# Layer tables split early on GpSimd, the first weight chunk in two column ranges, and x of the first pair loaded tile by tile

**Profiler page.** One profiled execution on the slowest core, in us unless ns is written; L12 is line 12 of the kernel. 1 busy time (PEld: TensorE's weight loads), 2 busy tenths in 40 slices (PEclk: granted clock), 3 DMA queues, 4 the chain that ended last, 5 costly groups with the idle time before them and its releaser, 6 DMA issues.

```text
span 95.5 us, 1684 instructions
## 1 busy us (share of the span) xinstructions
PE 86.6 (91%) x582; PEld 82.5 (86%) x582; DVE 54.9 (57%) x171; ACT 38.4 (40%) x104; POOL 19.1 (20%) x48
## 2 busy tenths in 40 slices
PE   5999779999899199999699999999999999989980
PEld 5799669999899099999499999999999999979960
DVE  4870169499597512116938826837826849644730
ACT  4902196553837400424335235154235155232440
POOL 7214000000793970721200020300020200000000
PEclk9999999999999999999999999999999999999997
DMA  2979999944009999400000841102000202000205
GB/s 33 372 228 359 413 394 260 330 161 127 11 5 164 105 121 108 148 7 0 3 3 0 185 151 51 59 0 110 0 0 33 83 0 110 0 0 0 110 27 193
DMA packets 6475, 10.66 MB, mean 112 GB/s; under 512 B 691, under 2 KB 3507, under 8 KB 6468
## 3 DMA queue, kind: packets, MB, share of 16 engines
q1 hardware_dynamic: 6466, 10.57, 40.1%
q10 hardware_dynamic: 2, 0.00, 0.0%
HBM read 7.44 MB, written 2.10 MB: 100 GB/s over the span
## 4 chain that ended last, share of the span: by engine, by line
PE 66%; DVE 13%; DMA 6%; SPq 4%; ACT 3%; issue 3%; DVEq 0%
PE acc L371 40%; PE layer L371 7%; PE layer L441 7%; DMA cat_w_n<-in_cat_w_dram 6%; PE bank_x_u L371 3%; DVE cat_w_s L804 2%; PE layer L363 2%; ACT cat_w_s L648 2%; DVE m_f L829 2%; SPq L221 2%; PE acc L508 2%; PE bank_gated L371 1%; DVE gated L845 1%; SPq L228 1%; DVE lora_b_s L804 1%
## 5 line engine op out<-in xcount | busy, mean ns | idle before, releaser
L371 PE MATMUL acc<-m_b,x_t 128*128 128x408 f32 x84 | 17.9, 355 | 2.0 <-issue 2.0
L371 PEld LDWEIGHTS acc<-m_b,x_t 128*128 128x128 f32 x84 | 15.0, 188 | 2.4 <-issue 2.4
L371 PE MATMUL acc<-cat_w_s 128*128 128x392 f32 (+1 forms) x96 | 15.4, 313 | 0.7 <-DVE cat_w_s L804 0.7
L371 PEld LDWEIGHTS acc<-cat_w_s 128*128 128x128 f32 x96 | 14.6, 188 | 0.9 <-DVE cat_w_s L804 0.9
L371 PE MATMUL acc<-m_a,x_t 128*128 128x256 f32 x84 | 12.2, 285 | 0.0
L371 PEld LDWEIGHTS acc<-m_a,x_t 128*128 128x128 f32 x84 | 11.1, 189 | 0.1
L441 PE MATMUL layer<-m,x_t 128*128 128x168 f32 x64 | 10.3, 307 | 0.7 <-issue 0.7
L441 PEld LDWEIGHTS layer<-m,x_t 128*128 128x128 f32 x64 | 9.3, 190 | 1.0 <-issue 0.9
L319 POOL CAST m_b<-lora_g 128x64 fp32r<-128x64 f32 x8 | 2.4, 298 | 31.0 <-PE acc L371 31.0
L648 ACT ACTIVATE x_t<-x_f 128x512 fp32r<-128x512 f32 x8 | 5.1, 633 | 6.7 <-DVE x_f L857 6.3
L804 DVE TENSOR_TENSOR cat_w_s<-cat_w_n,cat_w_s 128x904 fp32r<-128x904 f32 (+1 forms) x5 | 5.4, 1121 | 3.3 <-ACT cat_w_s L648 3.3
(11 more groups left out here) (107 smaller groups left out, 149.1 us busy)
## 6 DMA issues: line engine op xcount, KB each, us to landing
x_t<-in_x_turned_dram SPq DMA_DIRECT2D x4, 512.0 KB, 5.5
cat_w_n<-in_cat_w_dram SPq DMA_DIRECT2D x4, 452.0 KB, 7.2
out_dram<-y SPq DMA_DIRECT2D x7, 256.0 KB, 2.0
w_cat_n<-in_w_cat_dram SPq DMA_DIRECT2D x4, 340.5 KB, 3.8
g_stack<-g SPq DMA_DIRECT2D x3, 324.0 KB
lora_a_g<-in_lora_a_dram SPq DMA_DIRECT2D x8, 64.0 KB, 2.1
cat_w_n<-in_cat_w_dram SPq DMA_DIRECT2D x1, 512.0 KB, 8.3
lora_g<-in_lora_dram SPq DMA_DIRECT2D x8, 64.0 KB, 3.1
```

What stands on the lines that cost most here:

```text
L371: last = pe.matmul(dst, left[a], right[b], start=start and n == 0, stop=stop and n == 2, skip_group_check=True)
```

**Starting point.**

| | us |
|---|---|
| median of 3 runs (97.91, 99.09, 99.43) | 99.09 |
| the profiled execution's own time | 97.89 |
| its span in the profile | 95.5 |
| TensorE busy | 86.6 (91%) |
| VectorE busy | 54.9 (57%) |
| ScalarE busy | 38.4 (40%) |
| GpSimd busy | 19.1 (20%) |
| SyncE issues the eight gathers of the layer-1 adapters | 11.66 to 15.62 |
| SyncE issues the load of the expert tables, which lands 4.7 us later | 15.66 |

**Task.**

```python
# layer 0: condition product, then a top-1 mixture of 8 rank-16 experts
c0 = x @ W0.T + bias0 + 0.5 * (x @ loraA0[label0]) @ loraB0.T
s0 = c0 @ route0.T                      # 8 scores a row
g0 = onehot(argmax(s0)) * max(s0)
x1 = x + sum_e ((g0[e] * (c0 @ A0[e].T)) @ B0[e].T)
# layer 1: condition product, then a top-2 mixture plus a base product
c1 = x1 @ W1 + (x1 @ loraA1[label1]) @ loraB1[label1]
p  = softmax(c1 @ router1.T); g1 = top-2 of p, scaled to sum 1
out = x1 + c1 @ Wbase.T + b_base + 2 * sum_e ((g1[e] * (c1 @ A1[e].T)) @ B1[e])
```

**Change tried.** The load of x for the first pair is issued as two loads, one for each tile, on two semaphores, and the first weight chunk as two loads: its columns 392 to 904 behind the first tile of x, and columns 0 to 392 behind the second. ScalarE, VectorE and TensorE handle the two column ranges of that chunk one after the other. On GpSimd, the first two tiles' adapter columns are placed first, and both expert tables are then split there (high and low), in place of ScalarE's two copies and VectorE's one operation. On TensorE the first batch's side product is split after two chunks where it was split after three, a base product of the first pair moves ahead of two transposes, and in the last pair one chunk moves ahead of an adapter product. VectorE runs the second tile's first gate ahead of two sums. The core of the diff:

```diff
     NFIRST = NCAT + HB
+    FIRST_COLS = [((NB, NFIRST), (0, NB))] + [((0, NFIRST),)] * (KC - 1)
+    FIRST_SPLITS = [len(FIRST_COLS[0]) + k for k in range(KC)]
     assert S == P and ER == P and BR == P and D == 4 * P
...
+        exp_b1_n = exp_b_n[:, 1, :]
...
 
-            def load_cat1_w1(k):
-                sp.dma_start(cat1_w1_n[:, k, 0:NFIRST], cat1_w1[:, k, 0:NFIRST]).then_inc(cat1_w1_in[k], 16)
+            def load_first(k, n):
+                a, b = FIRST_COLS[k][n]
+                sp.dma_start(cat1_w1_n[:, k, a:b], cat1_w1[:, k, a:b]).then_inc(cat1_w1_in[k][n], 16)
 
...
                 gather_a0(b, named0[b])
-            load_x(0)
-            load_cat1_w1(0)
+            x0 = x_turned[0].rearrange("p c s t -> s p c t")
+            sp.dma_start(x_t[0][:, :, 0, :], x0[0]).then_inc(x_loaded[0], 16)
+            load_first(0, 0)
+            sp.dma_start(x_t[0][:, :, 1, :], x0[1]).then_inc(x0_rest_in, 16)
+            load_first(0, 1)
             for k in range(1, KC):
-                load_cat1_w1(k)
+                load_first(k, 0)
             sp.dma_start(cat1_w1_n[:, :, NFIRST:NW], cat1_w1[:, :, NFIRST:NW]).then_inc(w1_rest_in, 16)
             _, named1 = nc.values_load_multi_w_load_instructions(
...
             place_a0(1, 1)
+            pool.wait_ge(lora1_gathered, 16 * B)
+            place_a1(0, 0)
+            place_a1(1, 1)
+            pool.wait_ge(exp_b_in, 16)
+            exp_b0 = [e[:, :, :].rearrange("p c n -> p (c n)") for e in exp_b0_s]
+            pool.tensor_copy(exp_b0[HIGH], exp_b_n[:, 0, :]).then_inc(exp_b0_high, 1)
             pool.wait_ge(exp_b0_high, 1)
-            low(exp_b0_s[LOW][:, :, :].rearrange("p c n -> p (c n)"), exp_b_n[:, 0, :],
-                exp_b0_s[HIGH][:, :, :].rearrange("p c n -> p (c n)")).then_inc(exp_b0_low, 1)
+            low(exp_b0[LOW], exp_b_n[:, 0, :], exp_b0[HIGH]).then_inc(exp_b0_low, 1)
+            pool.tensor_scalar(exp_b1_n, exp_b_n[:, 1, :], SCALE_FFN1, None, ALU.mult).then_inc(exp_b1_scaled, 1)
+            pool.wait_ge(exp_b1_scaled, 1)
+            pool.tensor_copy(exp_b1_s[HIGH][:, :], exp_b1_n).then_inc(exp_b1_high, 1)
+            pool.wait_ge(exp_b1_high, 1)
+            low(exp_b1_s[LOW][:, :], exp_b1_n, exp_b1_s[HIGH][:, :]).then_inc(exp_b1_low, 1)
             for c in range(FIRST):
                 low_m1(c, 0)
                 low_m1(c, 1)
             low_m1(2, 0)
-            pool.wait_ge(lora1_gathered, 16 * B)
-            place_a1(0, 0)
-            place_a1(1, 1)
             low_m1(2, 1)
             place_next_a0(1)
...
 
-                pe.wait_ge(cat1_w1_low, k + 1)
+                if k == 0:
+                    for n in (1, 0):
+                        pe.wait_ge(cat1_w1_low, 2 - n)
+                        for c in range(FIRST):
+                            multiply_w1(c, n, range(1))
+                    return
+                pe.wait_ge(cat1_w1_low, FIRST_SPLITS[k])
                 for c in range(FIRST):
                     multiply_w1(c, 0, range(k, k + 1))
...
                     pe.wait_ge(x_loaded[q % 2], 16 * (q // 2 + 1))
+                elif q == 0:
+                    pe.wait_ge(x0_rest_in, 16)
                 pe.wait_ge(a0_placed, t + 1)
...
             multiply_lora_b1(1)
-            pe.wait_ge(cat1_w1_low, KC + 1)
+            pe.wait_ge(cat1_w1_low, FIRST_SPLITS[-1] + 1)
             multiply_w1(2, 0, range(KC // 2))
...
             pe.wait_ge(*low_of(F_M1[2][0]))
-            side1(0, 0, range(KC - 1))
+            side1(0, 0, range(KC // 2))
             multiply_w1(3, 0)
...
                 score0(q, 0)
-                side1(p, 0, range(KC) if p > 0 else range(KC - 1, KC))
+                side1(p, 0, range(KC) if p > 0 else late)
                 if p > 0:
...
                 turn_u1(p, 1)
+                if p == 0:
+                    base1(p, 1, early)
...
                 adapt_base1(p, 0)
                 ffn1(p, 0)
                 adapt_side1(p, 1)
                 if q < PAIRS - 1:
-                    base1(p, 1, early)
+                    if p > 0:
+                        base1(p, 1, early)
                     ffn0(q)
                     base1(p, 1, late)
...
             turn_u1(p, 0)
-            side1(p, 1, range(1, KC // 2))
+            side1(p, 1, range(1, KC - 1))
             adapt_side1(p, 0)
-            side1(p, 1, late)
+            side1(p, 1, range(KC - 1, KC))
             ffn1(p - 1, 1)
             base1(p, 0, early)
...
             def high_first(k):
-                act.wait_ge(cat1_w1_in[k], 16)
-                copy(cat1_w1_s[HIGH][:, k, 0:NFIRST], cat1_w1_n[:, k, 0:NFIRST]).then_inc(cat1_w1_high, 1)
+                for n, (a, b) in enumerate(FIRST_COLS[k]):
+                    act.wait_ge(cat1_w1_in[k][n], 16)
+                    copy(cat1_w1_s[HIGH][:, k, a:b], cat1_w1_n[:, k, a:b]).then_inc(cat1_w1_high, 1)
 
             def zero_stack(n):
...
             high_m1(0, 1)
-            act.wait_ge(exp_b_in, 16)
-            copy(exp_b0_s[HIGH][:, :, :].rearrange("p c n -> p (c n)"), exp_b_n[:, 0, :]).then_inc(exp_b0_high, 1)
             high_m1(1, 0)
...
             high_m1(2, 1)
-            copy(exp_b1_s[HIGH][:, :], exp_b_n[:, 1, :], scale=SCALE_FFN1).then_inc(exp_b1_high, 1)
             high_m1(3, 0)
...
             dve.tensor_copy(m0[1][:, :, 0:SIDE], m0[0][:, :, 0:SIDE]).then_inc(m0_copied, 1)
-            low_w1(0, 0, 0, NFIRST)
+            for n, (a, b) in enumerate(FIRST_COLS[0]):
+                low_w1(n, 0, a, b)
             dve.wait_ge(const_step, 6)
             dve.wait_ge(g0_high, 1)
             low(g0[2 * R0:3 * R0 + 1, :], bank_x1_u1[2 * R0:3 * R0 + 1, 0:SIDE], g0[2 * R0:3 * R0 + 1, :]
                 ).then_inc(g0_low, 1)
             for k in range(1, KC):
-                low_w1(k, k, 0, NFIRST)
+                low_w1(FIRST_SPLITS[k] - 1, k, 0, NFIRST)
...
-            low_w1(KC, slice(0, KC), NFIRST, NW)
+            low_w1(FIRST_SPLITS[-1], slice(0, KC), NFIRST, NW)
             dve.wait_ge(lora_b1_high, 1)
             low(lora_b1_s[LOW][:, :, :, :], lora1_g[:, :, 1, :, :].rearrange("p b c r -> p c r b"),
                 lora_b1_s[HIGH][:, :, :, :]).then_inc(lora_b1_low, 1)
             route0(0, 0)
+            route0(0, 1)
             sum_m1(0, 0)
             sum_m1(0, 1)
-            route0(0, 1)
             sum_m1(1, 0)
             sum_m1(1, 1)
...
             sum_m1(2, 1)
-            dve.wait_ge(exp_b1_high, 1)
-            dve.scalar_tensor_tensor(out=exp_b1_s[LOW][:, :], in0=exp_b_n[:, 1, :], scalar=SCALE_FFN1,
-                                     in1=exp_b1_s[HIGH][:, :].bitcast(F32), op0=ALU.mult, op1=ALU.subtract
-                                     ).then_inc(exp_b1_low, 1)
             sum_m1(3, 0)
...
```

More of the change, by code:

```diff
@@ L158, in adaln_ffn_kernel @@
         w0_cat0_in = [sem(f"w0_cat0_in_{k}") for k in range(KC)]
-        cat1_w1_in = [sem(f"cat1_w1_in_{k}") for k in range(KC)]
+        cat1_w1_in = [[sem(f"cat1_w1_in_{k}_{n}") for n in range(len(FIRST_COLS[k]))] for k in range(KC)]
         a0_gathered = [sem(f"a0_gathered_{p}") for p in range(PAIRS)]
@@ L162, in adaln_ffn_kernel @@
             sem(n) for n in ("w0_turned", "warm_filled", "zero_filled", "stack_zeroed"))
+        exp_b1_scaled, x0_rest_in = sem("exp_b1_scaled"), sem("x0_rest_in")
         b_base_split, last_y_ready = sem("b_base_split"), sem("last_y_ready")
```

**Outcome.** Run time went down by 3.4%.

The changed kernel took 94.61 us (median of 10 runs, 93.94 to 95.13), and ten runs of the kernel before gave 97.88 us (97.17 to 99.43). The ratio is 0.9659, with a 95% interval of 0.9618 to 0.9700: 3.4% faster, about 3.3 us.

What follows compares the result with a forecast made beforehand. TensorE was taken to bound the kernel. Columns 1.9 + start 1.0 + late reorderings 0.8 + earlier gate 0.2, less 1.4 lost again at adapter B, is 2.5 us, so 96.6 us, range 95.5 to 98.0.

Steps and rivals of the forecast that it cites:

- the two late reorderings of TensorE: Filler before the gate transposes covers 0.61 us at 47.66 us, one more chunk 0.35 us at 84.89 us: 0.8 us.
- the wait for the columns: TensorE's 2.04 us idle until 33.26 us, before batch 0's side product, waits for adapter columns from GpSimd: 1.9 us back.
- The start: Idle 0.69 and 0.67 us shrink, about 1.0 us gained; lost again at adapter B's product, perhaps 0.3 to 0.6 us more.
- The earlier gate of batch 1: Batch 1's gate, run earlier, was to give 0.2 us.
- The danger on GpSimd: Five table passes end near 27 us, m1 splits near 31; 2 us longer reopens the 2.04 us gap: 98.6 us.

Runs made afterwards that it cites:

- both sets of experiments: Four follow-up kernels run on one chip beside 7 runs of the kernel before, and two more run on another chip beside 7 more.

**Why the prediction was right in direction and too small.**

The kernel got 3.3 us faster where 2.5 us were forecast, and 94.61 us lies below the range of 95.5 to 98.0 us. The mechanism was right: the main cause of the gain is that TensorE no longer rests 2 us for adapter columns that GpSimd placed last. What failed are sizes. Of the 2.0 us between the forecast 96.6 us and 94.61 us, 1.2 us are the base of 99.09 us that the sum subtracted from, where ten runs gave 97.88 us. The other 0.8 us are in the main two terms of the sum that were put too small: the two late reorderings of TensorE (0.8 us forecast, 1.29 measured) and the wait for the columns (1.9 us forecast, 2.34 measured).

**The main cause was named rightly.** The forecast said that TensorE's 2.04 us of rest before the first side product of layer 1 is the wait for adapter columns, which GpSimd placed last in its queue, and that 1.9 us would come back. Measured from the start of the m1 product ahead of it to the start of the side product, it was 2.20 us (4.68 us before, 2.48 after), and 2.34 us with the stretch behind it. It is shown from both sides: the kernel before with only this placing moved to the front took 95.81 us, with the same 2.48 us in its trace; the changed kernel with only this placing moved back rested 2.07 us again and took 96.01 and 96.72 us at a full or nearly full clock. The second half of the cause had no price of its own: with the columns early and nothing else changed, the third chunk of the side product waits 0.42 us for its low half of m1, so the columns alone are worth 1.60 us in the trace. That the change asks for two chunks there and not three is taken to give the other 0.74 us; this share is what is left over between traces, and was not run by itself.

**The reorderings late in TensorE's list were sized by the wrong number.** The forecast took the idle times of the rows, 0.61 and 0.35 us, and made 0.8 us of them. Measured between the same instructions, the two places became 0.73 and 0.56 us shorter, 1.29 us in all, and the kernel before with these two reorderings alone shows 0.74 and 0.56 us at the same places in its trace (its times, 97.50 us in the median, are too uneven in clock to show it). A wait costs more than the idle time printed before it, since matmuls overlap and the row of the last one before the wait reaches into the wait. In the last pair, for instance, three side matmuls take 0.57 us from their start to the next start when nothing waits (82.76 to 83.33 us after the change), and took 1.15 us ahead of the idle time of 0.35 us (83.74 to 84.89 us before it): 0.58 us more. So a wait is priced from the start before it to the start behind it.

**The start was forecast 0.4 us later and came 0.66 us later, in the main for another reason.** The step was that TensorE gains 1.0 us by the earlier half of x and first columns, and loses it again at the product with adapter B, because that table's gathers sit behind two more DMA issues. TensorE did start the weight products 1.08 us earlier (12.71 and not 13.79 us). The gathers were issued 0.81 us later (12.47 us and not 11.66), and had landed by 19.36 us, but in the trace of the changed kernel they did not hold this product: ScalarE began with the table at 19.63 us, right behind work that had waited for TensorE's transposes at 18.04 us. What came late was the second weight chunk: ScalarE started on it at 14.01 us and before at 12.80, and TensorE waited 1.39 us for it. The forecast step is not wholly wrong: with the tables back at their old engines, and these loads as in the changed kernel, the second chunk came 1.1 us sooner, and then the gathers were the last wait, 0.61 us on ScalarE and 0.46 us on TensorE. Loading x tile by tile makes the second chunk late. With x in one load, and the first weight chunk still in two column ranges, the kernel took 93.29 us and moved 371 and 396 GB/s from 9 to 11 and from 11 to 13 us, where the changed kernel moved 263 and 309; with the whole start as before it took 93.41 us. So this part of the change costs it 1.2 to 1.3 us by the medians, and none of the gain comes from it. The 0.66 us is too low a figure for it, because the profiled execution of before reached this product at 21.49 us, and four others with x in one load at 20.71 to 21.23 us. The two column ranges alone bring nothing at the end (93.29 against 93.41 us).

The Trainium skill, page "DMA: Bandwidth & Descriptors", section "Specifications", gives 512 B as the least size of a transfer at line rate. Here x in pieces of just that size went with 263 and 309 GB/s in place of 371 and 396 with its 4 KB pieces. If it is the size of the pieces and not the one load more, which no run separates, line rate is not reached at 512 B here, and the measurement decides.

**The earlier gate of batch 1 was put at 0.2 us and gave nothing.** It brought the next product 0.54 us forward (from 0.66 us late to 0.12 us late at 24.52 us), and TensorE then waited 0.47 us for VectorE's split of the gates, so that the expert product starts 0.66 us late again. From the adapter-B product to this expert product it is 5.58 us before and after. With the expert tables back at their old engines and the gate still early it is 6.02 us: the earlier gate puts VectorE's first sums of m1 behind it and so ScalarE's work on them later, and by these traces it costs nothing only because ScalarE also lost its copy of the table. The 0.44 us that the tables' move is worth in the changed kernel is thus no part of the gain over the kernel before.

**The danger on GpSimd did not come.** The forecast feared that GpSimd's five table passes would push its splits of m1 so late that the 2 us rest opened again. The passes took 0.61 to 1.50 us each and ended at 27.66 us, near the forecast 27. The low half of m1 that the last of the two chunks needs was ready at 30.80 us, and TensorE started the side product at 31.72, right behind its own work.

**The base was off.** The forecast subtracted from 99.09 us, the median of three runs between 97.91 and 99.43; ten runs gave 97.88. The profiled execution of before, whose rows the sum was made of, had taken 97.89 us. From there the same sum gives 95.4 us, just outside the range as well. Of the remaining 0.8 us the terms above explain 0.5: by the traces, 2.20 + 0.14 + 0.73 + 0.56 - 0.66 = 2.97 us where 2.5 were forecast, and the spans differ by 3.0. The last 0.3 us lie between the two traces and the medians, and stay open.

**What to carry to other kernels.**

When an engine rests and the profile names no releaser, look for what that instruction needs and when each of it was finished: here the end of a 0.32 us operation, last in a queue of larger ones, stood 0.10 us before the start. Moving such a small piece to the head of its queue gave 1.60 us here, and then the next-later need set the time (the third chunk), so ask for less at that point too. Price a wait on TensorE by the starts of the instructions around it and not by its printed idle time, and take the base from an execution whose trace the sum is made of. A load split for an earlier first piece can cost more than it gives when the transfers behind it are waited for too: here TensorE began 1.08 us earlier and then waited 1.39 us.

**What the runs showed of the hardware.**

**The clock can fall behind a rest.** In the kernel with the two reorderings alone TensorE was busy for 0.03 of the 2.00 us up to 33.0 us, went on at 32.98 us at full clock, and from about 34 to 37 us was granted 0.50 of it, the lower level of 1.2 GHz. From that side product to the next scores it took 39.84 - 32.98 = 6.86 us, where the kernel before took 5.29 in its trace: 1.57 us more. Over all executions whose mean clock is on record, the kernels that rest 2 us at this place (the one before, beside both sets of experiments, the one with only the reorderings, and the one with the columns late) had a mean clock of 0.982 or less in 11 of 22, and those that do not rest there in none of 28. The 2 us rest thus costs more in some executions than its own length. In others it does not: in the trace of the changed kernel with the columns placed late, TensorE rests 2.07 us at this place and the granted clock is 1.00 in all stretches behind it. Where the clock fell is seen in one trace only; for the others the mean clock is all that is on record.

**VectorE and GpSimd hold each other up.** VectorE's split of 128x512 values, with both inputs in SBUF, took 0.68 to 0.69 us in the kernel with the tables back at their old engines, where both began while GpSimd was idle, and 1.51 us in the changed kernel, where one began at 32.0 us, inside GpSimd's split of 31.81 to 32.93 us. In the other direction, GpSimd's split of 128x392 took 1.03 to 1.04 us in some places, and 1.45 us with the tables back, where it began at 31.63 us while VectorE's split ran. The Trainium skill, page "SBUF — State Buffer", section "SBUF: two separate sides", says that the shared port pair goes to whichever of the two starts first, for the whole instruction; the traces agree within 0.15 us: what was left of the other engine's operation (0.9 and 0.56 us) plus the engine's own time would be 1.6 us both times, and 1.51 and 1.45 us were measured. From the start of the side product to the next start TensorE took 1.11 us with the tables back, 1.23 us in the changed kernel, and 1.58 us in the kernel with x in one load, where a wait for VectorE's x split is printed at 0.20 us. So the overlap cost TensorE up to 0.12 and 0.47 us.
